# Probabilities spread by VectorE alone, and inverse roots of the layer norms by Newton steps

### What does this kernel compute?

```
x = x + attention(layernorm(x))
    # 16 heads of 64. 4 local heads: softmax over a window of 3 buckets of 8 tokens.
    # 12 sorted heads: R = softmax(relu(sums of q and k of each bucket @ sort_w)),
    #   keys and values = [R-mixed buckets, own bucket]: softmax over 16 keys; then @ w_out + b_out
x = x + ffn(x)
    # a = layer_norm(x) * nw + nb; top-1 gate over 8 experts, capacity 512, in token order
    # out = gelu MLP of a (residual branch) * coef0 + chosen expert's gelu MLP * gate * coef1
def _layernorm(x, eps=1e-05):
    return (x - mean(x)) / sqrt(var(x) + eps)      # ffn's: eps 1e-12
```

### Which lines change?

VectorE spreads all eight groups of the probabilities in one instruction. GpSimd's part, its semaphore and the wait of `probs` for it are gone. The dispatch on GpSimd no longer stands behind the spread of unit 14: it waits for the slots itself, after which a small addition into a new tile stands. Each layer norm's inverse root starts from an integer estimate of the bits (shift, multiply and add) and has three Newton steps on VectorE: twelve small instructions instead of a root on ScalarE and five on VectorE. ScalarE's square roots and their semaphores are gone in both blocks.

```
--- before.py
+++ after.py
@@ -27,7 +27,6 @@
 GROUPS = 8
 WIN = 10 * W
 WIDE = 12 * W
-POOL_GROUPS = 3
 HALF = 32
 HALF_WIDE = 9 * W
 PAD = W + SEQ + 3 * W
@@ -40,6 +39,7 @@
 ROW_NB = ROW_NW + 1
 VEC = ROW_NB + 1
 OUT_OF_SEQUENCE = -1.0e30
+INVERSE_ROOT_SEED = 0x5F3759DF
 PART = TILES // TURNS
 ROW = D + 4
 BLOCK = PART * ROW
@@ -71,12 +71,13 @@
 def layer_norm_scale(nc, link, small, n, wide=PART):
 
     _, rstd, a, b, v = (small[:, i * wide:i * wide + n] for i in range(5))
-    link(nc.vector.reciprocal(rstd, a))
-
-    link(nc.vector.tensor_tensor(b, rstd, rstd, ALU.mult))
-    link(nc.vector.tensor_tensor(b, b, v, ALU.mult))
-    link(nc.vector.tensor_scalar(b, b, -0.5, 1.5, ALU.mult, ALU.add))
-    link(nc.vector.tensor_tensor(rstd, rstd, b, ALU.mult))
+    link(nc.vector.tensor_scalar(a.bitcast(I32), v.bitcast(I32), 1, None, ALU.logical_shift_right))
+    link(nc.vector.tensor_scalar(rstd.bitcast(I32), a.bitcast(I32), -1, INVERSE_ROOT_SEED, ALU.mult, ALU.add))
+    nc.vector.tensor_scalar(a, v, -0.5, None, ALU.mult)
+    for _ in range(3):
+        link(nc.vector.tensor_tensor(b, rstd, rstd, ALU.mult))
+        link(nc.vector.tensor_tensor(b, b, a, ALU.mult))
+        link(nc.vector.scalar_tensor_tensor(rstd, b, 1.5, rstd, ALU.add, ALU.mult))
 
 
 def layer_norm_rows(nc, small, out, x, n, wide=PART):
@@ -95,9 +96,9 @@
 
 NEXT_AFTER = {("softmax", 0): [("next norm", "stats")], ("softmax", 8): [("next norm", 0)], ("values", 8): [("next norm", 1)],
               ("softmax", 10): [("next bias",)]}
-NORM_AFTER = {("softmax", 1): [("ffn norm", "x1")], ("values", 1): [("ffn root", 0)], ("softmax", 3): [("ffn norm", "scale y")],
+NORM_AFTER = {("softmax", 1): [("ffn norm", "x1")], ("softmax", 3): [("ffn norm", "scale y")],
               ("values", 3): [("ffn norm", "y")], ("softmax", 4): [("ffn base",)], ("values", 4): [("ffn norm", "of y")],
-              ("values", 5): [("ffn root", 1)], ("softmax", 7): [("ffn norm", "scale rows")],
+              ("softmax", 7): [("ffn norm", "scale rows")],
               ("values", 6): [("ffn norm", "rows")], ("values", 7): [("at", 0), ("at", 1)], ("values", 8): [("gates",), ("gating", "shift")],
               ("to keys", 10): [("gating", "exp")],
               ("softmax", 11): [("gating", "choose")], ("values", 11): [("prefix",), ("gating", "locate")],
@@ -357,6 +358,7 @@
     G = Gating(nc, ctx, "a", PART)
     carry = x_sb[:, TOK:TOK + EXPERTS]
     live = sb("live", 1)
+    dispatching = sb("dispatching", 1)
     disp, moe, at_dram = dispatch_tensors(nc, A)
 
     WORK_BANKS = 3
@@ -375,7 +377,6 @@
     pool_chain = sem("pool_chain")
     norm_chain = sem("norm_chain")
     ffn_var = sem("ffn_var")
-    ffn_root = sem("ffn_root")
     y_ready = sem("y_ready")
     base_ready = sem("base_ready")
     rows_ready = sem("rows_ready")
@@ -392,7 +393,6 @@
     mlp_loaded = sem("mlp_loaded")
     gate_chain = sem("gate_chain")
     var_ready = sem("var_ready")
-    root_ready = sem("root_ready")
     xn_ready = sem("xn_ready")
     next_var = sem("next_var")
     xt_full = sem("xt_full")
@@ -420,7 +420,6 @@
     inv_done = sem("inv_done")
     p_ready = sem("p_ready")
     p_spread = sem("p_spread")
-    p_spread_dve = sem("p_spread_dve")
     e_full = sem("e_full")
     e_done = sem("e_done")
     o_full = sem("o_full")
@@ -462,17 +461,15 @@
 
         return view(keys, 0, P, KEYS + pp * TOK, cols)
 
-    def spread(engine, u, g0, g1):
+    def spread(u):
 
         if u < 4:
-            shape, src, m = (g1 - g0, 4, 24), [[24, g1 - g0], [0, 4], [1, 24]], (mask_loc, [[0, g1 - g0], [24, 4], [1, 24]])
-            n, k = WIDE, 24
+            shape, src, m, n = (GROUPS, 4, 24), [[24, GROUPS], [0, 4], [1, 24]], (mask_loc, [[0, GROUPS], [24, 4], [1, 24]]), WIDE
         else:
-            a = 2 * (g1 - g0)
-            shape, src, m = (a, W, W), [[W, a], [0, W], [1, W]], (mask_sort, [[0, a], [W, W], [1, W]])
-            n, k = P, 16
-        return engine.tensor_tensor(p_wide[:, g0 * n:g1 * n].rearrange("p (a m b) -> p a m b", m=shape[1], b=shape[2]),
-                                    view(probs, 0, P, g0 * k, src), view(m[0], 0, P, 0, m[1]), ALU.mult)
+            a = 2 * GROUPS
+            shape, src, m, n = (a, W, W), [[W, a], [0, W], [1, W]], (mask_sort, [[0, a], [W, W], [1, W]]), P
+        return nc.vector.tensor_tensor(p_wide[:, 0:GROUPS * n].rearrange("p (a m b) -> p a m b", m=shape[1], b=shape[2]),
+                                       view(probs, 0, P, 0, src), view(m[0], 0, P, 0, m[1]), ALU.mult)
 
     def full(eng, banks, job):
 
@@ -645,22 +642,16 @@
                     xv = x_tiles(it, 0, PART)
                     nc.gpsimd.tensor_tensor(xv, xv, yr[:, :, 0:D], ALU.add).then_inc(base_ready, 1)
                 elif step[0] == "dispatch":
+                    if step[1] == 0:
+                        pool.wait_ge(slots_ready, it + 1)
+                        pool.wait_ge(ids_ready, it + 1)
+                        nc.gpsimd.tensor_tensor(dispatching[:, :], ident[:, 0:1], ident[:, 1:2], ALU.add)
                     for t in range(step[1], step[2]):
                         nc.gpsimd.indirect_dma_start(out=disp[:, :], out_offset=bass.IndirectOffsetOnAxis(ap=G.slot_i[:, t:t + 1], axis=0),
                                                      in_=yr[:, t, :], in_offset=None).then_inc(scattered, 16)
                     if step[2] == PART:
                         pool.wait_ge(scattered, it * (16 * PART) + 16 * PART)
                         pool.sem_inc(rows_free, 1)
-                elif step[0] == "softmax":
-
-                    u = step[1]
-                    pool.wait_ge(p_ready, it * UNITS + (u + 1))
-                    if u == 14:
-                        pool.wait_ge(slots_ready, it + 1)
-                        pool.wait_ge(ids_ready, it + 1)
-                    if u:
-                        pool.wait_ge(e_full, it * UNITS + u)
-                    spread(nc.gpsimd, u, 0, POOL_GROUPS).then_inc(p_spread, 1)
 
         with pool.Fori(0, TURNS - 1) as it:
             turn(it, TURN, turn_banks(it))
@@ -682,12 +673,7 @@
 
             for step in steps:
                 kind = step[0]
-                if kind == "ffn root":
-                    act.wait_ge(ffn_var, it * 2 + (step[1] + 1))
-                    n = PART if step[1] else WIDE_LN
-                    nc.scalar.activation(ln_small[:, 2 * WIDE_LN:2 * WIDE_LN + n], ln_small[:, 4 * WIDE_LN:4 * WIDE_LN + n],
-                                         ACT.Sqrt).then_inc(ffn_root, 1)
-                elif kind == "at":
+                if kind == "at":
                     n = step[1]
                     full(act, banks, step)
                     nc.scalar.activation(a_cols[:, n * 512:n * 512 + 512], bank(banks, step), ACT.Identity,
@@ -767,9 +753,6 @@
                     nc.scalar.copy(att_t[:, pp * TOK + b * SEQ:pp * TOK + (b + 1) * SEQ], ps_o[:, :]).then_inc(o_done, 1)
 
         act.wait_ge(nw_loaded, 32)
-        act.wait_ge(var_ready, 1)
-        nc.scalar.activation(ln_small[:, 2 * WIDE_LN:2 * WIDE_LN + PART], ln_small[:, 4 * WIDE_LN:4 * WIDE_LN + PART],
-                             ACT.Sqrt).then_inc(root_ready, 1)
         for n in range(2):
             transposed(n)
         turn(-1, FIRST, first_banks())
@@ -790,7 +773,7 @@
 
             dve.wait_ge(x_loaded[0], 16)
             layer_norm_stats(nc, link, lambda t: xg[:, t, :], bn, ln_small, PART, 1e-5, var_ready, WIDE_LN)
-            dve.wait_ge(root_ready, 1)
+            dve.wait_ge(var_ready, 1)
             layer_norm_scale(nc, link, ln_small, PART, WIDE_LN)
             for half in range(2):
                 t0 = 4 * half
@@ -807,7 +790,7 @@
             rmax, rsum, rinv = (rstat[:, 16 * k:16 * k + SORT_HEADS] for k in range(3))
             hs = [(0, 8), (8, 12)]
             R_LINKS = 4
-            NORM_LINKS = 2 * (3 + 5) + 3
+            NORM_LINKS = 2 * (3 + 11) + 3
 
             def rlink(k, ins):
                 ins.then_inc(r_link, 1)
@@ -877,14 +860,12 @@
                 dve.wait_ge(sum_done, it * UNITS + (u + 1))
                 nc.vector.reciprocal(stat[:, 2 * GROUPS:3 * GROUPS], stat[:, GROUPS:2 * GROUPS]).then_inc(inv_done, 1)
                 dve.wait_ge(inv_done, it * UNITS + (u + 1))
-                if u:
-                    dve.wait_ge(p_spread, it * UNITS + u)
                 nc.vector.tensor_tensor(probs[:, 0:GROUPS * k].rearrange("p (g k) -> p g k", k=k), sv3,
                                         view(stat, 0, P, 2 * GROUPS, [[1, GROUPS], [0, k]]), ALU.mult).then_inc(p_ready, 1)
                 dve.wait_ge(p_ready, it * UNITS + (u + 1))
                 if u:
                     dve.wait_ge(e_full, it * UNITS + u)
-                spread(nc.vector, u, POOL_GROUPS, GROUPS).then_inc(p_spread_dve, 1)
+                spread(u).then_inc(p_spread, 1)
 
             norm_links = [0]
 
@@ -904,7 +885,7 @@
                 if part == "x1":
```

(28 more changed lines are left out.)

3 lines of the change are left out of this document (removed).

### What did one profiled run look like?

The page is one execution under the profiler, slowest core; times in us unless marked ns, Lnnn a source line. Parts: engine busy times, 40 slices in busy tenths (PEclk is TensorE's granted clock), DMA queues, the critical chain, the costliest instruction groups (busy, mean ns, idle before and its releaser), DMA issues. The chain is left out here.

```text
span 845.3 us, 20356 instructions
## 1 busy us (share of the span) xinstructions
PE 745.0 (88%) x7894; PEld 564.5 (67%) x7894; DVE 461.6 (55%) x1233; ACT 425.9 (50%) x711; POOL 217.2 (26%) x229
## 2 busy tenths in 40 slices
PE   0889999997889999869899998899999869979993
PEld 0666777785667777747677777667677755756663
DVE  1266766664767556637666566376655825521214
ACT  0457474635466645445675454474846216524430
POOL 9501211215113112151131211512211240213451
PEclk9989999999999989999999899999999968989997
DMA  7282304321222132302221324022233113032317
GB/s 221 40 242 62 65 22 102 62 57 33 49 50 57 41 87 51 62 28 53 51 52 51 76 51 87 28 51 55 48 79 71 29 47 133 13 121 77 108 48 211
DMA packets 65593, 60.66 MB, mean 72 GB/s; under 512 B 7863, under 2 KB 59741, under 8 KB 65373
## 3 DMA queue, kind: packets, MB, share of 16 engines
q1 hardware_dynamic: 63196, 54.57, 26.6%
q0 software_dynamic: 2304, 4.81, 1.6%
HBM read 15.82 MB, written 13.25 MB: 34 GB/s over the span
## 5 line engine op out<-in xcount | busy, mean ns | idle before, releaser
L474 POOL TENSOR_TENSOR p_wide<-probs,mask_sort 128x384 f32<-128x384 f32 x48 | 77.0, 1604 | 373.5 <-DVE probs L882 373.4
L1077 PEld LDWEIGHTS ps_o<-p_t,vals 128*64 128x64 f32 (+1 forms) x2048 | 68.7, 143 | 41.1 <-ACT p_t L760 32.2
L1058 PEld LDWEIGHTS ps_e<-ident,p_wide 128*128 128x128 f32 (+1 forms) x512 | 59.6, 143 | 50.3 <-POOL p_wide L474 41.9
L1058 PE MATMUL ps_e<-ident,p_wide 128*128 128x128 f32 (+1 forms) x512 | 72.1, 286 | 23.9 <-POOL p_wide L474 23.4
L1077 PE MATMUL ps_o<-p_t,vals 128*64 128x64 f32 (+1 forms) x2048 | 76.5, 230 | 11.3 <-ACT p_t L760 5.7
L760 ACT COPY p_t<-ps_e 128x1024 f32<-128x1024 f32 (+1 forms) x64 | 64.7, 1011 | 34.2 <-PE ps_e L1058 33.4
L1151 PE MATMUL work<-xn_cur,w_qkv 128*128 128x512 f32 x160 | 80.7, 621 | 0.8 <-DVE r_exp L826 0.5
L737 ACT COPY q_diag<-work 64x512 f32<-64x512 f32 x128 | 74.2, 580 | 4.8 <-PE work L1151 3.2
L1392 ACT ACTIVATE h_t<-ps_h,cols 128x512 f32<-128x512 f32 x64 | 43.9, 687 | 57.6 <-PE ps_h L1548 57.5
L681 ACT COPY v_nat<-work 128x512 f32<-128x512 f32 x64 | 37.4, 586 | 64.5 <-PE work L1143 64.5
L767 ACT COPY att_t<-ps_o 128x512 f32<-128x512 f32 x64 | 37.7, 589 | 63.7 <-PE ps_o L1077 63.2
(11 more groups left out here) (257 smaller groups left out, 1335.4 us busy)
## 6 DMA issues: line engine op xcount, KB each, us to landing
vals<-v_nat SPq DMA_DIRECT2D x192, 64.0 KB
vals<-v_re SPq DMA_DIRECT2D x192, 64.0 KB
vals<-v_nat SPq DMA_DIRECT2D x48, 80.0 KB
disp<-keys SPq DMA_DIRECT2D x1, 2112.0 KB, 8.8
xe_all<-disp SPq DMA_DIRECT2D x8, 264.0 KB, 4.7
x_sb<-in_x_dram SPq DMA_DIRECT2D x4, 512.0 KB, 7.4
moe<-keys SPq DMA_DIRECT2D x1, 2048.0 KB, 14.9
at<-a_cols SPq DMA_DIRECT2D x4, 512.0 KB, 2.7
```

Of the source, the lines that this page charges most:

```text
L474: return engine.tensor_tensor(p_wide[:, g0 * n:g1 * n].rearrange("p (a m b) -> p a m b", m=shape[1], b=shape[2]), view(probs, 0, P, g0 * k ...
L1058: last = nc.tensor.transpose(ps_e[0:n, g * P:g * P + P], p_wide[:, g * n:g * n + n], ident[:, :])
L1077: last = nc.tensor.matmul(ps_o[64 * j:64 * j + 64, g * 64:g * 64 + 64], vals[c % 2][0:n, o:o + 64], p[:, j], start=True, stop=True)
```

### How fast was the old version?

| | before |
|---|---|
| median of 3 runs | 843.4 us (842.02 to 846.7) |
| the profiled execution's own time | 847.01 us |
| its span | 845.3 us |
| TensorE busy | 745.0 us (88%) |
| VectorE busy | 461.6 us (55%) |
| ScalarE busy | 425.9 us (50%) |
| GpSimd busy | 217.2 us (26%) |
| TensorE busy, 60 to 240 us | 165.75 of 180 us |
| TensorE busy, 240 to 420 us | 164.11 of 180 us |
| granted clock, mean | 0.952 |

### What was expected?

TensorE, nearly saturated in the attention turns, sets the time by its work plus gaps waiting for a softmax chain. Savings of 7 + 5 + 3.8 + 4 = 20 us turn 843.4 into 823 us, range 814 to 834.

### Faster or slower?

The edit saved 1.5% of the run time.

The changed kernel took 828.7 us (median of 4 runs, 827.07 to 830.2); the kernel before, run beside it, 842.7 us. The ratio on record is 0.9848, with a 95% interval of 0.9802 to 0.9894 (the medians by themselves give 0.983): 14 us less, where 20 were forecast. The ratios leave out slow runs, those more than 1.5% above the fastest of their kernel; only two of the twelve of experiment 5 are such, and without them its median is 842.7 us instead of 843.7.

What follows compares the result with a forecast made beforehand.

Steps and rivals of the forecast that it cites:

- the term of the spread: Attention turns: probabilities ready about 0.4 us sooner at 23 TensorE waits, 9 us, of which 7 were counted.
- the three terms of the roots: Square roots gone from ScalarE: 5 us in the turns, 3.8 us at the start, 4 us in the last block.
- the table loads in the turns: Attention turns: eight 1.28 us loads before the exponential, each delaying the whole chain, go; about 5 us.
- the 0.90 us of one wait: Attention turns: TensorE's next transposes waited 0.90 us at a table load before the exponential; eight give about 5 us.
- the start: Kernel start: VectorE's 11.7 us root wait ends; ScalarE's first copy moves from 23.03 to near 19.2 us, saving 3.8 us.
- the last block: Last block: two roots and their loads go, 2 us before the first gelu and about 2 us behind 710 us.
- The feared side: VectorE's 38 us more precede score masking and bank emptying, TensorE waits for those, 860 us; chance of slower 0.03.

Runs made afterwards that it cites:

- experiment 5: Kernel with VectorE alone spreading and roots on ScalarE, plus a GpSimd addition after each spread before TensorE is released: 843.7 us against 840.3, ratio 1.0022.
- the first four experiments: Spread alone 827.8 us; Newton steps alone 837.4; whole change with idle roots in the turns 831.5; whole change with GpSimd's large clearings held back 826.5; each against 842.5.

### Why was the prediction right in its range, and which terms were off?

The forecast was 823 us (814 to 834) for 843.4; measured were 828.7 against 842.7. Direction and range held. The sum of 20 us was made of 7 for the shorter spread and 13 for the roots, and this is nearly the reverse of what the chip shows. That the sum came out within 6 us is luck: the term of the spread was half of what it brought, and the three terms of the roots were all too large.

**The main cause is the spread.** With VectorE spreading all groups and the roots left on ScalarE the kernel took 827.8 us against 842.5, a ratio of 0.982: as much as the whole change (828.7 and, measured again, 829.0). It is the time at which TensorE is told, and nothing else of it: when the same spread was reported to TensorE 0.4 to 0.5 us late, by a small addition on GpSimd, the kernel took 843.7 us against 840.3 for the kernel before, so the gain was gone. That VectorE's small instructions no longer stand behind GpSimd's spread is true (those right behind the 64 spreads took 36.9 us before and 29.6 after) but did not carry the time: reported late, they still took 29.6 us.

**The forecast said 7 us: probabilities ready 0.4 us sooner, times the 23 places where TensorE waited, less something for slack.** The mechanism was right and that size too, for the waiting. The step that failed is that it was the whole effect. The spread alone raised TensorE's mean granted clock from 0.959 to 0.971. The clock has two levels, the lower half the higher, and this is 20 us less at the lower one (half clock); over 84 runs of these kernels the span is 0.36 us longer for each us at half clock, so this is an estimated 7 us. The remaining 7 us are the waits: 816.7 less 809.3 us with the clock taken out. In the whole change the clock's part is smaller: measured again it had 55.2 us at half clock against 64.7 in the kernel before beside it, an estimated 3 us of its 11, and 8 us are left for the waits. Reporting the spread late took nearly all of the clock's gain away: 60.5 us at half clock against 64.7. The clock term was not in the sum at all, although the page before showed a mean of 0.952. The page "TensorE: Matmul & The Clock Gate" of the Trainium skill (Part 1: The HAM clock gate) describes a clock that is released by TensorE's activity and taken back in idle time. The direction agrees with the runs here, but the falls are not all at gaps: in the kernel after, TensorE had been busy for 1.1 to 1.6 of the last 3 us before four of the six falls in the units, and for 2.6 and 3.0 us before the other two. Why the drops fall where they do was not tested.

**The forecast gave 5 us to the table loads in the turns: eight times 1.28 us ahead of the exponential.** With an idle root in the same places in the whole change, the kernel took 831.5 us, where the whole change took 828.7 and 829.0: at most 3 us, with intervals that overlap. The load was on the chain of its own unit, as forecast: TensorE waited for the spread in all eight of these units in each profiled kernel with the loads (8.0 us before, 5.5 with the shorter spread, 8.5 where that was reported late) and in none without them. But what follows soon did not hang on that chain. Near 232 us the exponential came 1.48 us sooner without the load, and TensorE then stood behind ScalarE's emptying of banks, so 0.37 us were left one step later. The step that failed is that the 0.90 us of one wait were multiplied by eight without asking which wait would end last after it. The Trainium skill ("ScalarE: Activation LUTs", What ACT_TABLE_LOAD costs) states 1,283 ns for the load, which is what every load here shows, and another 1,380 ns for a drain at each switch, which the trace does not: in the kernel before a load starts at 235.06 us, as the copy that began at 234.45 and took 0.59 ends, and the root follows at 236.35.

**The forecast gave 3.8 us to the start: VectorE no longer waits for a root behind a small load.** It got 1.7 us at the first copy, and between 1.4 and 2.1 us at the spread of unit 1 where kernels with the same time at half clock before it are compared (62.97 us before, 60.86 with the Newton steps alone and 61.13 after; 59.81 us with the spread alone and 58.46 when the whole change was profiled again). Two things took the rest: the first instructions of the Newton chain took 3.48, 1.84 and 1.30 us instead of 0.17, because GpSimd was clearing large tiles, and the copy had to load a table of its own (1.28 us) on the path. With the clearings held back the same instructions took 0.17 us, the copy started at 18.78 us (19.2 was forecast), and the kernel took 826.5 us. The Trainium skill ("SBUF — State Buffer", Who interferes with whom) says that GpSimd and VectorE share a pair of ports which one holds for a whole instruction, and that `tensor_scalar` can be one of the forms that need it; the trace agrees, since each slow instruction ended within 0.1 us of the clearing in front of it.

**The forecast gave 4 us to the last block: two roots and their loads go.** They brought nothing there that shows. From its first matmul to the end it took 147.6 us before and 145.4 after in the profiled executions, but it had 23.3 us at half clock before and 19.1 after, and its length goes with that and not with the roots. The whole change with idle roots in the turns, which has no root in the last block, took 147.4 us with 23.2 us at half clock; the kernel whose spread was reported late, which has both roots there, took 145.3 with 19.0. The step that failed is that a root's loads and VectorE's wait for it (5.18 us for the second) were taken for time of the kernel, although the block's length does not depend on them. Before the first gelu nothing is gained either, since the gelu's own load, formerly done beside TensorE's first matmuls, now comes behind them (683.30 us, matmuls from 681.14). The gelu starts 3.5 us after the first matmul, where it was 3.1 us.

**The roots together** are thus worth 5.1 us when they go alone (837.4 against 842.5 us) and nothing measurable on top of the spread, where 13 were forecast. At an undiminished clock they are worth an estimated 0 to 3 us on top of it (809.3 us against 806.5 and 808.1; set beside the runs of the kernel before that belong to each, 7.4 us saved against 7.8), but the kernel with the spread alone had the higher clock (0.971 against 0.966 and 0.967). Whether the Newton chains cause that lower clock or its place among so few runs is chance stays open.

**The feared side did not come.** VectorE got 31.6 us more work, against an estimate of 38, and TensorE's waits for it at the masked scores stayed where they were, 4.9 us before and 5.5 after. VectorE, busy for 60% of the span, had room for it.

### What carries over to other kernels?

Where TensorE is near saturation, shorten the step it waits for most often, and expect two gains: the wait, and the clock. Take the price of the clock from runs of the same kernel, whose mean clocks and spans differ by themselves, and before a stage's shorter time is put down to a change, compare its time at half clock in both executions. A split of work between VectorE and GpSimd is judged by when the last part is done while both run, not by each one's share. A delay that is seen on one unit's chain is multiplied by its count only after looking one step further, at what ends the next wait without it.

### What did the runs show of the hardware that was not expected?

GpSimd's share of the spread was slow when VectorE's share ran beside it. Two spreads of the kernel before, and the dispatch between them (timeline):

```profile
361.33 1.63 POOL L474 TENSOR_TENSOR p_wide<-probs,mask_sort 128x384 f32<-128x384 f32 x1 [11.39 <-DVE probs L882]
...
366.98 1.45 POOL L649 DMA_INDIRECT disp<-y_rows,slot_i_a  x1 [0.30 <-issue]
368.44 1.01 POOL L474 TENSOR_TENSOR p_wide<-probs,mask_sort 128x384 f32<-128x384 f32 x1
```

The first started 0.04 us after VectorE's spread of the same unit and took 1.63 us; the second stood behind GpSimd's indirect DMAs until VectorE's spread was long over, and the same 384 columns took 1.01 us. A third, in unit 47, began 0.32 us after VectorE's and took 1.35 us. So the overlap cost each share up to 0.62 us, while VectorE's 0.825 us, begun a little before it, followed the same slope per column as without GpSimd (1.225 us for all 1,024). The split did not bring what two engines side by side promise. The Trainium skill ("SBUF — State Buffer", Who interferes with whom) has a rule for it: a VectorE instruction with two inputs in SBUF contends with a GpSimd instruction that reads SBUF. The numbers agree.

The same lines show a second cost of the split: in units 31 and 63 GpSimd's share began 1.67 and 1.69 us after VectorE's, behind the dispatch in GpSimd's program.

The span grew by 0.36 us with each us at half clock, and runs of one kernel alone differ by 11 us in time (837.79 to 848.62 us for the kernel before, beside the first four experiments). A single profiled execution of each kernel is therefore not enough here: the one of before (847.01 us) lay 4 us above the median beside which it was compared.
